# Cross-attention of the first layer with its weights folded into the context, in a two-layer transformer on eight cores

**Trace summary.** One profiled execution on the slowest core, in us unless ns is written; L12 is line 12 of the kernel. 1 busy time (PEld: TensorE's weight loads), 2 busy tenths in 40 slices (PEclk: granted clock), 3 DMA queues, 4 the chain that ended last, 5 costly groups with the idle time before them and its releaser, 6 DMA issues.

```text
span 383.1 us, 7237 instructions; the slowest of 8 cores (378.6 to 383.1 us)
## 1 busy us (share of the span) xinstructions
PE 361.3 (94%) x2624; PEld 296.7 (77%) x2624; DVE 285.2 (74%) x626; ACT 236.2 (62%) x520; POOL 220.0 (57%) x320
## 2 busy tenths in 40 slices
PE   4898999999999999999999999999999989989987
PEld 3776777777777778999999998867776656888976
DVE  2766399889998992577855988798888976479472
ACT  1556578685887872287455426349788998423372
POOL 4396920033289991379641849758678862363660
PEclk9589999999999999999999999999999999999999
DMA  6482003104124221004200144300102211030000
GB/s 178 168 286 97 3 0 84 55 2 137 54 113 166 84 82 56 2 11 157 85 0 2 42 151 151 126 2 0 57 20 69 69 65 55 3 109 2 2 0 27
DMA packets 8834, 26.53 MB, mean 69 GB/s; under 512 B 1216, under 2 KB 2528, under 8 KB 8800
## 3 DMA queue, kind: packets, MB, share of 16 engines
q1 hardware_dynamic: 8512, 25.87, 20.2%
q10 hardware_dynamic: 288, 0.21, 0.3%
HBM read 25.82 MB, written 0.26 MB: 68 GB/s over the span
## 4 chain that ended last, share of the span: by engine, by line
PE 76%; DVE 11%; ACT 6%; issue 2%; DMA 2%; POOL 1%; SPq 0%; DVEq 0%; ACTq 0%
PE bank L588 36%; PE bank L707 11%; PE bank L694 11%; PE bank L674 9%; PE bank L961 2%; PE bank L890 2%; ACT probs L1232 2%; DMA x<-x_dram 2%; PE bank L932 1%; ACT probs L1246 1%; PE bank L948 1%; DVE neg_max L1802 1%; DVE h_low L1496 1%; DVE probs L1808 1%; PE bank L602 1%
## 5 line engine op out<-in xcount | busy, mean ns | idle before, releaser
L1232 ACT ACTIVATE probs<-bank,neg_max 128x512 f32<-128x512 f32 x96 | 65.8, 699 | 11.7 <-DVE neg_max L1698 11.7
L1698 DVE TENSOR_REDUCE neg_max<-bank 128x1 f32<-128x512 f32 x96 | 61.1, 679 | 9.7 <-PE bank L674 9.7
L1239 ACT ACTIVATE probs_t_or_rot<-bank 128x512 f32<-128x512 f32 x72 | 41.9, 606 | 27.0 <-PE bank L694 27.0
L694 PEld LDWEIGHTS bank<-ident,probs 128*128 128x128 f32 x384 | 42.1, 140 | 15.7 <-issue 7.7
L694 PE MATMUL bank<-ident,probs 128*128 128x128 f32 x384 | 52.5, 278 | 1.2 <-ACT probs_t_or_rot L1239 0.7
L707 PE MATMUL bank<-probs_t_or_rot,v_or_q 128*64 128x256 f32 x384 | 46.7, 385 | 0.2
L437 POOL TENSOR_TENSOR qk_or_ff_low<-stage,qk_or_ff_high 128x256 fp32r<-128x256 f32 x54 | 41.0, 792 | 6.5 <-DVE h_low L1499 6.1
L588 PE MATMUL bank<-h_high,qk_or_ff_high 128*128 128x256 f32 (+1 forms) x150 | 38.7, 340 | 2.7 <-ACT h_t L1155 1.7
L1718 DVE TENSOR_SCALAR probs<-probs,recips 128x512 f32<-128x512 f32 x64 | 38.0, 599 | 1.1
L707 PEld LDWEIGHTS bank<-probs_t_or_rot,v_or_q 128*64 128x64 f32 x384 | 25.8, 136 | 15.2 <-issue 4.8
L588 PE MATMUL bank<-h_low,qk_or_ff_high 128*128 128x256 f32 (+1 forms) x150 | 36.0, 322 | 1.5 <-DVE h_low L1499 1.5
(11 more groups left out here) (155 smaller groups left out, 876.8 us busy)
## 6 DMA issues: line engine op xcount, KB each, us to landing
stage<-w_out_dram SPq DMA_DIRECT2D x12, 512.0 KB, 3.2
stage<-w_qk_dram SPq DMA_DIRECT2D x7, 512.0 KB, 5.4
stage<-w_ff_dram SPq DMA_DIRECT2D x6, 512.0 KB, 4.0
stage<-ada_w_dram SPq DMA_DIRECT2D x5, 512.0 KB, 4.2
stage<-w_v_dram SPq DMA_DIRECT2D x4, 512.0 KB, 4.5
stage<-w_xq_dram SPq DMA_DIRECT2D x4, 512.0 KB, 3.3
stage<-ctx_k_dram SPq DMA_DIRECT2D x4, 384.0 KB, 3.7
stage<-ctx_v_dram SPq DMA_DIRECT2D x4, 384.0 KB, 4.8
```

The costliest lines, as they stand in the source:

```text
L694: ins = pe.transpose(bank[TURN_BANKS[i % 2]][:, jt * P:jt * P + P], probs[:, i, jt * P:jt * P + P], ident[:, :])
L1232: act.activation(probs[:, i, :], bank[SCORE_BANKS[i]][:, :], ACT.Exp, bias=neg_max[:, n % 8:n % 8 + 1], scale=1.0, accum_out=sums[:, n % 8 ...
L1239: act.activation(probs_t(nq)[:, i % 2, :, it * P:it * P + P], bank[TURN_BANKS[i % 2]][:, :].rearrange("p (j i) -> p j i", j=JT), ACT.Copy) ...
L1698: dve.tensor_reduce(neg_max[:, n % 8:n % 8 + 1], bank[SCORE_BANKS[i]][:, :], AX.X, ALU.max, negate=True).then_inc(z.neg_max, 1)
```

**Old kernel.**

| | before |
|---|---|
| time, median of 3 runs | 384.62 us (383.91 to 384.84) |
| profiled execution: its time / span of its slowest core | 385.27 us / 383.1 us |
| TensorE matmul busy | 361.3 us (94%) |
| VectorE busy | 285.2 us (74%) |
| ScalarE busy | 236.2 us (62%) |
| GpSimd busy | 220.0 us (57%) |
| chain that ended last: TensorE / VectorE / ScalarE | 76% / 11% / 6% |
| 60 to 100 us (self-attention, layer one): TensorE / VectorE / ScalarE busy | 40.00 / 36.01 / 30.28 us |
| 100 to 140 us (the same, later): TensorE / VectorE / ScalarE busy | 39.32 / 37.68 / 32.42 us |
| 157 to 185 us (cross-attention, layer one): TensorE / VectorE / ScalarE busy | 27.63 / 20.54 / 18.61 us |
| 185 to 202 us (its end): TensorE / VectorE / ScalarE busy | 16.80 / 10.97 / 7.59 us |

**Computes.**

```python
# x (4, 512, 256), ctx (4, 64, 192), 16 heads of 64
h = ada_ln(x, t, n2_w, n2_b)
q = (h @ q2).reshape(b, n, heads, -1)
k = (ctx @ k2).reshape(b, j, heads, -1)
v = (ctx @ v2).reshape(b, j, heads, -1)
sim = einsum('bihd,bjhd->bhij', q, k) * 64 ** -0.5
attn = softmax(sim, axis=-1)
out = einsum('bhij,bjhd->bihd', attn, v).reshape(b, n, -1)
x = out @ o2_w + o2_b + x
```

**Patch.** In layer one, cross-attention no longer projects q and no longer sums values. During self-attention `fold_a` multiplies the query weight by the context's keys (A, 256 x 16 heads x 64 rows, the scale included), and after it `fold_b` multiplies the context's values by the output weight (B). Scores are then `h` by A in three split products, and the output is the transposed probabilities, split in high and low, by B. A unit is now 128 tokens and 8 heads. ScalarE takes the exponential straight from the score bank, one instruction per head with its maximum as bias, where before VectorE shifted a whole unit and ScalarE took one exponential of it. To make A, values of layer one's context come out by channel (`by_pair`, as its keys do), later and in one step; the values of layer two's context move from the feed-forward of layer one to the pause after self-attention of layer two, in place of 14 of 20 filling transposes. The fifth value unit of layer one goes to bank 6 instead of 7, and so no longer waits for q's low part. The order of the weight chunks changes with it.

```diff
-V0_BANKS = [6, 4, 5, 6, 7, 6, 7, 6]
+V0_BANKS = [6, 4, 5, 6, 6, 7, 6, 7]
...
-                            pe.wait_ge(*((z.q, 2) if u == 4 else (z.v, 1 if u == 3 else u - 1)))
+                            pe.wait_ge(*((z.q, 2) if u == 5 else (z.v, {3: 1, 4: 4}.get(u, u - 1))))
...
         def beside(s):
+            for c in range(2):
+                if s == 2:
+                    ctx_keys(0, c, PROJ_BANK, c)
+                if s == 3:
+                    ctx_turned_values(c, PROJ_BANK)
+            if s in (4, 5):
+                fold_a(s - 4, 0)
...
-            if s in (2, 3):
-                ctx_keys(0, s - 2, PROJ_BANK)
-            if s in (4, 5):
-                ctx_values(0, s - 4, PROJ_BANK)
...
+        def fold_a(c, kt):
+            chunk = chunks[f"xq0_{c}"]
+            pe.wait_ge(*chunk.arrived)
+            for i in range(HP // 2):
+                at = i * D + kt * P
+                ins = mm(bank[PROJ_BANK][:, i * P:i * P + P], chunk.raw[:, at:at + P],
+                         k_diag[:, c * HP // 2 + i, :], start=True, stop=True)
+            ins.then_inc(sig[1].a_proj, 1)
+
+        def fold_b(f):
+            chunk = chunks[f"out1_{f // 2}"]
+            pe.wait_ge(*chunk.arrived)
+            if f >= 2:
+                pe.wait_ge(sig[1].b, f - 1)
+            for i in range(2):
+                at = (2 * (f % 2) + i) * D
+                ins = mm(bank[(O_BANK, PROJ_BANK)[f % 2]][:, i * D:i * D + D], v_diag[:, 2 * f + i, :],
+                         chunk.raw[:, at:at + D], start=True, stop=True)
+            ins.then_inc(sig[1].b_proj, 1)
...
+        def folded_score(g):
+            z, (t, c) = sig[1], divmod(g, 2)
+            if g >= 4:
+                pe.wait_ge(z.exp, g - 3)
+            elif g >= 2:
+                pe.wait_ge(z.b, g + 1)
+            at = c * CHUNK
+            w = [[p[:, at + kt * (CHUNK // 2):at + (kt + 1) * (CHUNK // 2)] for p in v_or_xq_w]
+                 for kt in range(KT)]
+            mm_parts(bank[cross_score_bank(1, g)][:, :], w,
+                     [[y[:, kt, t * P:t * P + P] for y in h] for kt in range(KT)],
+                     h_low(norm_of(1, t // HT)), True).then_inc(z.scores, 1)
...
-        units = 2 * HP // 2
+        fold_b(0)
+        fold_b(1)
         h_ready(2)
-        front_q(1, 0)
-        front_q(1, 1)
-        pe.wait_ge(sig[1].ctx_k, 4)
-        pe.wait_ge(sig[1].ctx_v, 2)
-        for g in range(units):
-            cross_score(1, g)
...
+        pe.wait_ge(sig[1].a, 4)
+        folded_score(0)
+        fold_b(2)
+        folded_score(1)
+        fold_b(3)
+        norm_turn(3)
+        folded_score(2)
+        folded_score(3)
+        cross_turn(1, 0)
+        h_ready(3)
+        folded_score(4)
+        cross_turn(1, 1)
+        folded_score(5)
+        cross_turn(1, 2)
+        folded_out(0)
...
+        cross_turn(1, 7)
+        folded_out(3)
...
-                ctx_values(1, c, CTX1_BANKS[c])
         h_ready(6)
...
-        keep_warm(20)
+        for c in range(2):
+            ctx_values(1, c, CTX1_BANKS[c])
+        keep_warm(6, SCORE_BANKS[0])
         norm_turn(8)
...
+        def a_high(n):
+            act.wait_ge(sig[1].a_proj, n + 1)
+            act.activation(v_or_xq_w[0][:, n * (CHUNK // 2):(n + 1) * (CHUNK // 2)],
+                           bank[PROJ_BANK][:, :], ACT.Copy, scale=SCALE).then_inc(sig[1].a_high, 1)
...
+        def folded_exp(g):
+            z = sig[1]
+            act.wait_ge(z.neg_max, g + 1)
+            for r in range(8):
+                n, at = 8 * (g % 4) + r, slice(r * J, r * J + J)
+                ins = act.activation(cross_probs(1, g)[:, at], bank[cross_score_bank(1, g)][:, at],
+                                     ACT.Exp, bias=neg_max[:, n:n + 1], scale=1.0)
+            ins.then_inc(z.exp, 1)
...
+        do_round("ff0_2", "ff0_3")
+        b_high(0)
+        b_high(1)
+        b_high(2)
+        folded_exp(0)
+        b_high(3)
+        folded_exp(1)
         h_out(3)
...
+        for g in range(2, HP):
+            if g >= 3:
+                folded_turned_high(g - 3)
+            folded_exp(g)
...
+                if g in A_GROUPS:
+                    a_low(A_GROUPS.index(g))
```

More of the change, by code:

```diff
@@ L58, in out_bank @@
         return PROJ_BANK if k == 3 and t == 0 else t
-    return (CROSS_TURN_BANKS if k == 1 and t >= HT else LN_BANKS)[t % HT]
+    return (FOLD_BANKS if k == 1 and t >= HT else LN_BANKS)[t % HT]
 def ln_bank(m, kt):
@@ L76, in number, with cross_q_bank, cross_score_bank, cross_o_bank @@
     return engines[:g + 1].count(engines[g])
-def cross_q_bank(k, g):
-    if k == 4 and g >= 2:
+def cross_q_bank(g):
+    if g >= 2:
         return LN_BANKS[g - 2]
     return O_BANK if g == 1 else PROJ_BANK
+def cross_score_bank(k, g):
+    return FOLD_BANKS[g % 4] if k == 1 else g % 2
 def self_o_bank(k, g):
     return PROJ_BANK if k == 0 and g == 2 * HP - 2 else O_BANK
-def cross_o_bank(k, g):
-    return PROJ_BANK if (g % 2 if k == 4 else g == HP - 2) else O_BANK
+def cross_o_bank(g):
+    return PROJ_BANK if g % 2 else O_BANK
 class Signals:
@@ L225, in build @@
             s.ctx_v = sem(f"{name}_ctx_v")
-            s.q_proj = sem(f"{name}_q_proj")
-            s.q = sem(f"{name}_q")
+            if k == 1:
+                s.a_proj, s.a_high, s.a = (sem(f"{name}_{n}") for n in ("a_proj", "a_high", "a"))
+                s.b_proj, s.b_high, s.b = (sem(f"{name}_{n}") for n in ("b_proj", "b_high", "b"))
+                s.turned_high = sem(f"{name}_turned_high")
+            else:
+                s.q_proj = sem(f"{name}_q_proj")
+                s.q = sem(f"{name}_q")
+                s.probs_t = sem(f"{name}_probs_t")
+                s.o = sem(f"{name}_o")
+                s.o_high = sem(f"{name}_o_high")
             s.scores = sem(f"{name}_scores")
             s.neg_max = sem(f"{name}_neg_max")
-            s.shifted = sem(f"{name}_shifted")
+            if k == 4:
+                s.shifted = sem(f"{name}_shifted")
             s.exp = sem(f"{name}_exp")
@@ L343, in build @@
     add_ctx(0, "v", 1)
+    add_folded("xq0", 0, sig[1].a_proj)
+    add_ada(3)
+    add_folded("xq0", 1, sig[1].a_proj)
+    add_ada(4)
     add_out(0)
-    add_xq(0, (sig[0].v_proj, 2 * TT))
     add_ff0(0, (sig[0].q_proj, 6))
     add_ff0(1, (sig[0].q_proj, 8))
-    add_out(1, (out_done, outs_before(1, 0)), rounds="act")
+    add_folded("out1", 0, sig[1].b_proj)
+    add_folded("out1", 1, sig[1].b_proj)
     add_ff0(2, (sig[0].scores, 2 * TT * HP), rounds="act")
     add_ff0(3, (sig[0].scores, 2 * TT * HP), rounds="act")
-    add_v(1, 0, (sig[1].q_proj, 6), rounds="act")
+    add_v(1, 0, (sig[1].scores, HP - 1), rounds="act")
     add_out(2, (out_done, outs_before(2, 0)), rounds="act")
[L353 to L356, removed]
+    for c in range(2):
+        add_ctx(1, "k", c)
+    add_v(1, 1, (sig[1].scores, HP))
     add_qk(1, 0, (sig[2].up, FT + 2))
@@ L532, in _ @@
         add_bias(1, 1)
-        units = 2 * HP // 2
-        for g in range(units):
+        do_split("ff0_2")
+        for g in range(HP):
             cross_normalise(pool, "pool", 1, g)
-            do_split(*{0: ["out1_0"], 1: ["out1_1"], 2: ["ff0_2"], 3: ["ff0_3"], 4: ["v1_0"]}.get(g, []))
+            if g == 3:
+                do_split("ff0_3")
         norm_std(4)
         add_bias(2, 0)
+        do_split("v1_0")
         norm_std(5)
@@ L621, in out_begin @@
         def out_begin(k, t, n, low_done):
-            for c in range(2):
-                pe.wait_ge(*chunks[f"out{k}_{c}"].done)
+            if k == 1:
+                pe.wait_ge(sig[1].b, HP // 2)
+            else:
+                for c in range(2):
+                    pe.wait_ge(*chunks[f"out{k}_{c}"].done)
             out_part(k, t, range(n), low_done, ends=False)
@@ L888, in ctx_keys, with ctx_turned_values @@
             for i in range(HP // 2):
+                at = (side * HP // 2 + i) * J
                 for kt in range(2):
-                    ins = mm(bank[to][:, i * J:i * J + J], w[:, kt, i * P:i * P + P],
+                    ins = mm(bank[to][:, at:at + J], w[:, kt, i * P:i * P + P],
                              ctx_t[:, layer, kt, :], start=(kt == 0), stop=(kt == 1))
-            ins.then_inc(sig[3 * layer + 1].ctx_k_proj, 1)
+            return ins
+        def ctx_keys(layer, c, to, side=0):
+            by_pair(chunks[f"ctx_k{layer}_{c}"], layer, to, side)\
+                .then_inc(sig[3 * layer + 1].ctx_k_proj, 1)
+        def ctx_turned_values(c, to):
+            by_pair(chunks[f"ctx_v0_{c}"], 0, to, c).then_inc(sig[1].ctx_v_proj, 1)
         def ctx_values(layer, c, to):
@@ L917, in front_q, with cross_score @@
                                 for kt in range(KT)],
[L918 to L925, removed]
+                               [[y[:, kt, tokens(0)] for y in h] for kt in range(KT)],
+                               h_low(norm_of(4, 0)))
+            ins.then_inc(sig[4].q_proj, 1)
+        def folded_score(g):
```

(182 more changed lines are left out.)

144 lines of the change are left out of this document (74 added, 70 removed).

**Forecast.** TensorE was taken to bound the kernel where the change acts: 10.6 - 5.7 + 1.7 + 1.4 = 8.0 us less, with a microsecond allowed for new waits, partly paid by old ones. Predicted 377 us, range 373 to 382 us.

**Effect.** Faster: a run takes 0.63% less time than it did.

The changed kernel takes 381.07 us (median of nine runs, 380.45 to 383.71), the kernel before 383.91 us in runs beside them. The ratio is 0.9937 with a 95% interval of 0.9913 to 0.9962: about 2.4 us less, where 7.6 us less were forecast.

What follows compares the result with a forecast made beforehand.

Steps and rivals of the forecast that it cites:

- 5.7 us had been allowed: Self-attention of layer one: making A, 3.6 us, and the context's values by channel, 2.1 us more, both paid in full.
- TensorE bounds self-attention, so added matmuls are paid in full: Self-attention of layer one: TensorE has hardly a gap, so work put beside it costs its full time, 5.7 us.
- Making A costs four score units, 3.6 us: Self-attention of layer one: four steps of making A, each of a score unit's shape, add 3.6 us.
- the side where the kernel gets slower: Some eight bank handovers stall 1.5 us behind A's low part, exponentials cost 400 ns, nothing saved: about 391 us; slower 0.05.
- The context's values by channel cost 2.1 us more: Self-attention of layer one: values at the keys' price, 1.93 instead of 0.86 us, twice, add 2.1 us.
- Cross-attention falls by 10.6 us: Cross-attention of layer one: score units and weighted sums go, 14.0 us; making B adds 3.4 us; 10.6 us less.
- A microsecond of new waits: Allowance for new waits as ScalarE nears TensorE's time with B and the starting norms; the old stage's waits pay part.
- ScalarE may be the new limit: Cross-attention of layer one: exponentials 2.0 us a unit, 2.6 us with the copy; eight units 21 us, under TensorE's 30 us.
- The feed-forward loses 1.7 us of context values: Layer two's context values leave the feed-forward for a pause that had filling work: 1.7 us less.
- The fifth value unit fills 1.4 us of TensorE's wait: The fifth value unit, 1.40 us, can fill the 1.50 us in which TensorE waits for q's low part.
- the forecast's sum: Whole kernel: 10.6 - 5.7 + 1.7 + 1.4 = 8.0 us less, before the microsecond allowed for new waits.

**Why the prediction was wrong in size.**

The forecast was 377 us, 7.6 us less than 384.62; measured were 381.07 us, 2.8 us under the 383.91 us of the kernel before beside it, and by the ratio of 0.9937 about 2.4 us less. The main cause: cross-attention became 9.5 us shorter (43.2 to 33.7 us), but self-attention of the first layer, where the folded query weight A and the context's values are now made, became 7.4 us longer on two cores and 8.3 to 9.1 us on six, where 5.7 us had been allowed. With three of the four matmuls of each of A's steps and its copies left out, 3.2 to 3.4 us of that came back.

- *TensorE bounds self-attention, so added matmuls are paid in full.* Right. In the kernel before, 3.6 us of matmuls added beside the steps lengthened the stretch by 3.6 us, on the four cores at full clock.
- *Making A costs four score units, 3.6 us.* This step failed in size: the four steps in which A is made take 32.1 us against 27.0 us for four plain ones, so 5.1 us. Each block costs about 1.09 us instead of 0.89; with one of its four matmuls left a step is still 0.42 us longer, and the other three add 0.22 us each, so by estimate about 0.2 us a block are paid once, for putting it between other matmuls. The step after the first block takes another 0.7 us. Of that, 0.5 us are a wait: A's low part stands on VectorE behind the sums of an adaptive norm, and TensorE needs the bank. The prediction named this wait, but only on the side where the kernel gets slower; in the sum it was zero. (The 391 us of that side don't add up either: eight stalls of 1.5 us and 2.6 us for the other terms, with nothing saved in cross-attention, would be about 399 us.)
- *The context's values by channel cost 2.1 us more.* Nearly right: 2.3 us, with some waiting.
- *What was not in the sum: the clock.* Values and keys of two chunks each now run in one go of 3.8 us. On six of eight cores the granted clock falls to half for 3.4 us at the end of one of these runs, which costs 1.0 to 1.7 us net. With one chunk to a step, and the weights of an adaptive norm loaded early enough that TensorE doesn't wait, none of the six cores at full clock fell. In the kernel before none falls in self-attention at all. The slowest core sets the time, and in the profiled execution it is one of the six.
- *Cross-attention falls by 10.6 us.* Measured 9.5 us. TensorE's busy time in the stage falls by 11.3 us (42.65 to 31.35 us on core 3), but its idle time rises from 0.53 to 2.31 us, mostly two waits of 0.67 and 1.23 us for normalised probabilities. A microsecond of new waits had been allowed, part of it to be paid for by the waits of the old stage, but the old stage had only those 0.53 us.
- *ScalarE may be the new limit.* In part: eight exponentials take 1.74 us where about 2.0 were estimated, and ScalarE's work as a whole isn't the limit (it is busy 23.4 of the stage's 33.7 us on core 3). But with one exponential of 512 columns in their place the longer of the two waits went from 1.23 to 0.17 us, and the stage became 1.3 us shorter.
- *The feed-forward loses 1.7 us of context values.* Measured about 1.1 us: one of the two chunks had stood in front of a wait. On core 3 before, TensorE comes to the first transposes of xn behind that chunk without a wait; after, it waits 1.19 us there.

```profile
231.06 0.38 PE L602 MATMUL bank<-ident,xn 128*128 128x128 f32 x2
...
224.69 0.44 PE L621 MATMUL bank<-ident,xn 128*128 128x128 f32 x2 [1.19 <-DVE xn L1576]
```

- *The fifth value unit fills 1.4 us of TensorE's wait.* Right: the first two steps take 1.25 us less, and the wait for q's low part, 1.50 us before, is 0.17 us on core 3 after.

```profile
32.70 0.74 PE L607 MATMUL bank<-v_or_xq_w_high,h_high 128*128 128x512 f32 x2 [0.17 <-DVE qk_or_ff_low L1701]
```

On a core without half clock the stretches sum to 4.3 us less (9.5 + 1.25 + 1.1 - 7.4, and 0.1 lost in the rest), against 8.0 in the forecast's sum: 1.7 us of the miss are in self-attention, 1.1 in cross-attention, 0.6 in the feed-forward. The half clock takes another 1.0 to 1.7 us on six cores, which leaves 2.6 to 3.3 us; the part ahead of the first score, which differs by 4 to 5 us from core to core in either kernel, can make up what is missing to the measured 2.4 to 2.8 us, but that wasn't tried.

**What to carry to other kernels.**

Work that is moved out of a stage into one where the same engine has no gap is not hidden: price it there by the step that it lengthens, with the bank handover behind it, and not by the bare matmuls. When a wait is found that might come (here a copy behind another sum on VectorE), put it into the sum, not only into the worst case. Small matmuls spread over the steps instead of in one run of 3.8 us saved nothing here on the cores that kept full clock (124.2 to 124.4 us against 124.2 and 124.3 us), but 1.0 to 1.7 us against those that had fallen to half, so the granted clock behind such a run is worth a look on all cores.

**What the runs showed of the hardware.**

TensorE's clock fell while the engine was busy. Of the cores at full clock, 17 of 20 (six of eight in the changed kernel, seven of eight with one exponential for a unit, four of four without A) fell to half for 3.4 us at a run of 32 records of small matmuls (96 rows, 64 columns, 3.8 us); the fall began between 1.0 us before and 0.1 us after the run's end, and each core had it at one of its two runs only. With the keys multiplied twice in the kernel before, so that it has such runs too, none of four fell; but of the eight cores granted 0.81 of the clock at such runs (four there, four without A), six fell to half. With runs of half that length, no core fell in the kernel before, none of six with one chunk to a step and the loads in order, one of four with one chunk to a step alone (after a 1.77 us wait ahead of the run), and none of six granted 0.81. So the long run goes with the fall; which of the runs it hits is not settled.

The Trainium skill, "TensorE: Matmul & The Clock Gate", section "HAM oscillation — how this bites in real kernels", tells of a clock that falls when TensorE waits for transfers. On core 2 of the changed kernel it fell without such a wait: TensorE was busy 3.80 of the 3.80 us ahead of the fall.

Eight exponentials of 64 columns from PSUM overlap: the records of one unit last 306 to 364 ns each, and the eight take 1.74 us, 0.22 us each.
